# A shifted-tap mixer and a quantised convolution on one core: chunk 0 loaded on two queues, two of its frames normalised by ScalarE, and new orders on every engine

## The chip, the cores and the metric

The kernel runs on 1 core of one Trainium2 chip. The metric is the time of one execution on the device, in microseconds (us). Before the change three runs took 102.02, 106.86 and 109.68; the median is 106.86. A further execution was recorded by the profiler and took 102.44.

The engines are TensorE (PE; its weight loads are PEld), VectorE (DVE), ScalarE (ACT), GpSimd (POOL) and SyncE (SP). Each takes its instructions in the order of the program and waits at an instruction until its semaphores allow it. SP, ACT and POOL can start transfers (DMA).

## What is computed

The input x holds 32 frames (4 clips of 8) of 128 channels by 14 by 14, in float32. Two stages follow each other, each added to its input:

```python
x = x + _L0_conv_ref(_gn(x), L0_conv_W_weight)
x = x + _L1_conv_ref(_gn(x), L1_conv_weight, L1_conv_bias, L1_conv_delta, L1_conv_coded)
```

`_gn` is a normalisation of each frame over groups of 4 channels. The first stage computes, for every pixel of every frame, 4 heads of 5 weights (a product with a 20 by 128 matrix, then a softmax over the 5), and sums the frame and its 4 predecessors in the clip with these weights, each head for its 32 channels:

```python
w_logits = jnp.einsum('tbc,oc->tbo', xt, W_weight).reshape(T, B, H, K)
weights = jax.nn.softmax(w_logits, axis=-1)
win = windows.reshape(T, B, H, R, K)
out = jnp.einsum('tbhrk,tbhk->tbhr', win, weights).reshape(T, B, c)
```

The second stage rounds its normalised input to steps of 2**delta (one delta for 16 channels), clips it, and convolves it with a 3 by 3 kernel of 128 by 128 channels and padding 1; a bias is added.

## The kernel before

The 32 frames are 8 chunks of 4: the first half of each of the 4 clips (chunks 0 to 3), then the second halves (chunks 4 to 7). A chunk lies in SBUF as 128 channels by 4 times 196 pixels. It passes through these steps; names are those of the functions.

- **Load** (L248): one transfer of 392 KB a chunk, all issued by SP, with the convolution weights after chunk 3. ScalarE issues four small loads ahead of its work: the 20 by 128 tap weights, delta, coded and bias.
- **First normalisation.** `statistics(0, c, pair)` (VectorE, L998) takes mean and variance of two frames; `squared_means` (ScalarE L576, for chunk 0 VectorE L1006) squares the means; `moments` (TensorE L299) averages over the groups of 4 channels; `negative_mean`, `negative_square`, `deviation_squares` and `variance` (VectorE, L1016 to L1034) follow, each waiting for the one before; `inverse_deviation` (GpSimd L820) raises to the power -1/2, `shift` (L837) makes the offset. Chunks 0 and 1 are batches of their own, chunks 2 and 3, 4 and 5, 6 and 7 go together. `normalise` then writes g, frame by frame: on ScalarE (L569), except for chunk 0, whose four frames VectorE writes (L1046).
- **Tap weights.** `token_logits` (TensorE L317, eight matmuls in pairs of passes a chunk), the softmax (`taps_maximum`, `shifted_logits`, `taps_sum`, `sum_reciprocal`, `probabilities` on VectorE, `exponentials` on ScalarE), a split into a high and a low part (`high_parts` ScalarE L603, `low_parts` VectorE L1080), `turn_probabilities` (TensorE L330) and `take_rows` (ScalarE L608).
- **Taps.** `spread_tap` (TensorE L348) spreads the weights of one tap over the channels; `product(c, j)` (VectorE L1096) multiplies them with a shifted g. For a chunk's own tap `own_tap` (ScalarE L635) first adds the chunk's standard deviation, which brings in the residual x; this product, `product(c, 1)` in chunks 0 to 3, is written straight to x1. `add_tap` (GpSimd L868) adds the other products to x1, one after the other, and the first addition of a chunk waits for the own-tap product.
- **Second normalisation.** The same statistics, moments and powers on x1, a batch for each chunk, with `scale` (GpSimd L828) for the step; `scaled` (ScalarE L616) and `quantise` (L626) round two frames to integers.
- **Convolution** (TensorE L358): for two frames 9 offsets by two parts of the weights, 18 steps into one PSUM bank; 36 steps a chunk, 288 in all. `finish` (VectorE L1117) adds bias and x1, SP stores two frames at a time (L256).

The order is written out by hand, a list of calls for each engine; nothing else decides it. TensorE's list cuts the convolution into pieces, `convolve(n)` for n steps, with the other matmuls between them. `keep_warm(n, bank)` (L364) multiplies zeros. Tables at the top (L36 to L41) tell which waits the shared PSUM areas need in that order, and which frames VectorE normalises. Of the parameters two matter here: `is_general` guards branches that these inputs do not take, and the flag for it comes from VectorE (`general_flag`, L1139).

## Time and profile before

| | us |
|---|---|
| three runs | 102.02, 106.86, 109.68 |
| median | 106.86 |
| the profiled execution | 102.44 |
| its span, first to last instruction | 100.7 |

| engine | busy us | share of the span |
|---|---|---|
| TensorE, matmul | 92.9 | 92% |
| VectorE | 79.6 | 79% |
| GpSimd | 62.8 | 62% |
| ScalarE | 59.0 | 59% |

Busy time is summed over the whole span, and the stages of this kernel differ, so the shares alone do not name what sets the end. The chain of work that ended last is put together by the profile backwards from the last instruction; it lies 67% on TensorE and 18% on VectorE. Matmuls overlap their successors, so TensorE's busy time is an upper measure. A row such as "x_sb" can mean x or x1, whose buffers share a name there.

### The profile page before, as it was taken

Reading aid. Unit: us, or ns where it says so; the run is one execution under the profiler, and the core shown is the slowest. Engines: PE = TensorE matmul, PEld = TensorE weight load, DVE = VectorE, ACT = ScalarE, POOL = GpSimd, SP = SyncE. Lnnn points to the kernel's source line nnn. Section 1 sums busy time; section 2 is a strip of 40 time slices with the busy share of each in tenths; the row PEclk is TensorE's granted clock in tenths of the full one; section 3 lists DMA queues with packets and bytes.
Section 4 is the critical chain, followed back from the end, with each engine's and each line's share of the span. In section 5 each row is a group of like instructions: output and inputs, shape, how many; then the busy total and the mean of one; then the engine's idle time right before and its main releaser. Section 6 shows DMA issues by size and latency. Waiting matters only on the chain.

```text
span 100.7 us, 1925 instructions
## 1 busy us (share of the span) xinstructions
PE 92.9 (92%) x600; PEld 82.8 (82%) x603; DVE 79.6 (79%) x228; ACT 59.0 (59%) x153; POOL 62.8 (62%) x81
## 2 busy tenths in 40 slices
PE   5997998998599999999999999999999999999960
PEld 1345776484298999999999999999999999999950
DVE  1489999999988999999779986899879899322220
ACT  0400297798969879978690899353627638182000
POOL 5217665297098978899789799779977870410000
PEclk9999999999999999999999999999999999999999
DMA  2999940000000000202220022002010412220122
GB/s 31 301 332 377 336 138 3 7 0 0 0 0 3 3 7 0 80 0 86 80 80 0 7 80 80 3 0 85 31 50 0 137 32 80 83 83 24 59 80 80
DMA packets 8785, 7.19 MB, mean 71 GB/s; under 512 B 431, under 2 KB 8644, under 8 KB 8772
## 3 DMA queue, kind: packets, MB, share of 16 engines
q1 hardware_dynamic: 8592, 6.91, 21.7%
q8 instruction: 7, 0.11, 0.5%
q10 hardware_dynamic: 180, 0.11, 0.4%
q14 instruction: 6, 0.05, 0.1%
HBM read 3.81 MB, written 3.21 MB: 70 GB/s over the span
## 4 chain that ended last, share of the span: by engine, by line
PE 67%; DVE 18%; DMA 5%; POOL 3%; ACT 2%; issue 1%; SPq 0%; DVEq 0%; POOLq 0%
PE conv_ps L358 50%; PE tap_ps L348 9%; DVE st L998 6%; PE front_ps L317 5%; DMA x_sb<-in_x_dram 5%; POOL x_sb L868 3%; PE turn_ps L330 2%; DVE w_lo L1146 2%; DVE g_sb L1046 1%; ACT u_int L616 1%; PE turn_ps L299 1%; DVE rc L1068 1%; DVE x_sb L1096 1%; DVE front_ps L1073 1%; DVE parts L1080 1%
## 5 line engine op out<-in xcount | busy, mean ns | idle before, releaser
L358 PE MATMUL conv_ps<-q,w_hi 128*128 128x364 f32 (+1 forms) x144 | 48.7, 338 | 0.2 <-ACT q L626 0.2
L358 PE MATMUL conv_ps<-q,w_lo 128*128 128x364 f32 (+1 forms) x144 | 48.5, 337 | 0.0
L868 POOL TENSOR_TENSOR x_sb<-x_sb,prod 128x784 f32<-128x784 f32 (+3 forms) x26 | 38.6, 1486 | 6.5 <-DVE prod L1096 4.4
L358 PEld LDWEIGHTS conv_ps<-q,w_hi 128*128 128x128 f32 x144 | 27.3, 189 | 0.2 <-ACT q L626 0.2
L358 PEld LDWEIGHTS conv_ps<-q,w_lo 128*128 128x128 f32 x144 | 27.3, 189 | 0.0
L820 POOL TENSOR_TENSOR rstd<-ve,neg_half 128x4 f32<-128x4 f32 (+1 forms) x13 | 15.1, 1161 | 16.2 <-DVE ve L1034 16.2
L1096 DVE TENSOR_TENSOR prod<-g_sb,tap_ps 128x784 f32<-128x784 f32 (+3 forms) x28 | 22.0, 786 | 0.5 <-ACT tap_ps L635 0.2
L616 ACT ACTIVATE u_int<-x_sb,sh,scl 128x196 int32<-128x196 f32 x32 | 16.2, 557 | 7.3 <-POOL sh L837 7.3
L998 DVE BATCH_NORM_STATS2 st<-x_sb 128x6 f32<-128x392 f32 x32 | 17.4, 566 | 2.1 <-DMA x_sb<-in_x_dram 1.9
L1117 DVE SCALAR_TENSOR_TENSOR x_sb<-conv_ps,bias_mean,x_sb 128x196 f32<-128x196 f32 x32 | 11.8, 409 | 8.3 <-PE conv_ps L358 8.3
L348 PE MATMUL tap_ps<-rows,sel 128*128 128x392 f32 (+1 forms) x64 | 17.7, 355 | 0.3 <-issue 0.3
L317 PEld LDWEIGHTS front_ps<-wd_t,g_sb 128*98 128x98 f32 x128 | 14.2, 166 | 2.5 <-DVE parts L1080 1.5
L317 PE MATMUL front_ps<-wd_t,g_sb 128*98 128x20 f32 x128 | 14.0, 231 | 0.5 <-DVE g_sb L1046 0.2
L569 ACT ACTIVATE g_sb<-x_sb,sh,rstd 128x196 f32<-128x196 f32 x28 | 14.4, 545 | 0.0
L635 ACT ACTIVATE tap_ps<-tap_ps,std 128x196 f32<-128x196 f32 x32 | 11.6, 397 | 4.5 <-PE tap_ps L348 4.5
L348 PEld LDWEIGHTS tap_ps<-rows,sel 128*128 128x128 f32 x64 | 11.2, 190 | 1.3 <-issue 0.6
L364 PE MATMUL tap_ps<-warm 128*128 128x512 bf16 x32 | 10.9, 448 | 1.3 <-DVE warm L959 1.3
L1096 DVE TENSOR_TENSOR x_sb<-g_sb,tap_ps 128x784 f32<-128x784 f32 x8 | 7.7, 967 | 2.7 <-PE tap_ps L348 2.7
L576 ACT ACTIVATE st<-st 128x4 f32<-128x4 f32 (+1 forms) x12 | 2.5, 210 | 11.6 <-DVE st L998 11.5
L626 ACT CAST q<-u_int 128x392 fp32r<-128x392 int32 x16 | 8.3, 516 | 0.2
L299 PEld LDWEIGHTS turn_ps<-st,avg 128*128 128x128 f32 x26 | 4.4, 196 | 3.5 <-ACT st L576 3.2
L364 PEld LDWEIGHTS tap_ps<-warm 128*128 128x128 bf16 x33 | 3.7, 125 | 3.6 <-issue 1.6
(72 smaller groups left out, 77.9 us busy)
## 6 DMA issues: line engine op xcount, KB each, us to landing
x_sb<-in_x_dram SPq DMA_DIRECT2D x8, 392.0 KB, 6.7
out_dram<-x_sb SPq DMA_DIRECT2D x15, 196.0 KB, 2.5
wc_raw<-in_L_conv_weight_dram SPq DMA_DIRECT2D x1, 576.0 KB, 6.8
out_dram<-x_sb SPq DMA_DIRECT2D x1, 98.0 KB, 1.9
out_dram<-x_sb ACTq DMA_DIRECT2D x1, 98.0 KB, 2.1
wd_raw<-in_L_conv_W_weight_dram ACTq DMA_DIRECT2D x1, 10.0 KB
delta_row<-in_L_conv_delta_dram ACTq DMA_DIRECT2D x1, 0.0 KB
coded_row<-in_L_conv_coded_dram ACTq DMA_DIRECT2D x1, 0.0 KB
```

The source lines that it names most:

```text
L317: mm = pe.matmul(logits[:, o:o + NL], tokens, wd_t[:], start=True, stop=True)
L348: mm = pe.matmul(tap_buffer(c, j)[:, 2 * q + p:2 * q + 2, 0:PX], sel[:, q, k, :], rows[c % 2][:, p:2, :], start=True, stop=True)
L358: return pe.matmul(o, weights[:, dy * KS + dx, :], q[:, pair, r0 + dy - 1:r1 + dy - 1, c0 + 2 * (dx - 1):c1 + 2 * (dx - 1)], **flags)
L364: pe.matmul(bank, warm[:, 0:P], warm[:], start=True, stop=True)
L569: act.activation(cols(g_sb, c, i, PX), cols(x_sb, c, i, PX), ACT.Identity, bias=column(sh[0], c, i), scale=column(rstd[0], c, i)).then_inc ...
L616: op = act.activation(of_pair(u_int[i // 2][:], i % 2), cols(x1_sb, c, i, PX), ACT.Identity, bias=column(sh[1], c, i), scale=column(scl, c ...
L635: op = act.activation(t, t, ACT.Identity, bias=column(std, c, i))
L820: pool.tensor_tensor(frames_of(rstd[g], g, b), frames_of(ve[g], g, b), neg_half[:, 0:HB * len(BATCHES[g][b])], ALU.pow).then_inc(rstd_read ...
L868: pool.tensor_tensor(xs, xs, product_buffer(c, j)[:, f * PX:CW], ALU.add).then_inc(added, 1)
L998: op = dve.bn_stats(st[g][:, i:i + 2, :].rearrange("p i s -> p (i s)"), frames)
L1096: dve.tensor_tensor(dst[:, f:HB, :], frames, tap_buffer(c, j)[:, f:HB, 0:PX], ALU.mult).then_inc(prod_ready, 1)
L1117: op = dve.scalar_tensor_tensor(xs, of_pair(conv_ps[pair][:, 0:PAIR], i % 2), column(bias_mean, c, i), xs, ALU.add, ALU.add)
```

## The change

Five things change; every computed value stays the same but for which engine computes it.

1. SP's first transfer carries only the first two frames of chunk 0. ScalarE issues the transfer of its last two frames, as the first of its five, with a semaphore of its own (`x_in_rest`), on which the second statistic of chunk 0 waits.
2. VectorE normalises frames 0 and 1 of chunk 0, ScalarE frames 2 and 3.
3. The call lists of TensorE, ScalarE, GpSimd and VectorE are in a new order.
4. TensorE has 48 matmuls of `keep_warm` instead of 50, and the pieces of the convolution are cut differently.
5. The tables of waits follow the new order.

```diff
-ROWS_BEFORE_MOMENTS = [[0, 0, 0, 1, 2], [2, 4, 5, 5, 6, 7, 8, 8]]
+ROWS_BEFORE_MOMENTS = [[0, 0, 0, 1, 2], [2, 3, 5, 5, 6, 7, 8, 8]]
-MOMENTS_BEFORE_TURN = [(3, 0), (4, 0), (5, 1), (5, 1), (5, 2), (5, 4), (5, 5), (5, 6)]
-
-NORMALISED_BY_VECTOR = [(0, 0), (0, 1), (0, 2), (0, 3)]
+MOMENTS_BEFORE_TURN = [(3, 0), (4, 0), (5, 1), (5, 2), (5, 2), (5, 4), (5, 5), (5, 6)]
+
+NORMALISED_BY_VECTOR = [(0, 0), (0, 1)]
...
         def _(sp):
             for c in range(CH):
-                sp.dma_start(images(cols(x_sb, c)), x_d[:, ORDER[c] * HB:(ORDER[c] + 1) * HB, :]).then_inc(x_in[c], 16)
+                n = HB // 2 if c == 0 else HB
+                sp.dma_start(images(cols(x_sb, c, 0, n * PX)),
+                             x_d[:, ORDER[c] * HB:ORDER[c] * HB + n, :]).then_inc(x_in[c], 16)
...
         def _(act):
+            act.dma_start(images(cols(x_sb, 0, 2, PAIR)), x_d[:, ORDER[0] * HB + 2:(ORDER[0] + 1) * HB, :]).then_inc(
+                x_in_rest, 16)
             act.dma_start(wd_raw[:], w_dyn).then_inc(wd_in, 16)
...
             squared_means(0, 1)
+            normalise(0, 2, 4)
             squared_means(0, 2)
             exponentials(0)
+            normalise(1, 0, 2)
+            high_parts(0)
             high_weights(0)
-            high_parts(0)
-            normalise(1, 0, 4)
+            normalise(1, 2, 4)
+            mean_and_bias(0)
...
                 if g == 0:
-                    dve.wait_ge(x_in[c], 16)
+                    dve.wait_ge(x_in_rest if c == 0 and pair else x_in[c], 16)
...
             warm_zeros()
-            averaging_matrix()
             statistics(0, 0, 0)
             statistics(0, 0, 1)
+            averaging_matrix()
             squared_means(0, 0)
-            tap_weights()
-            expanded_rows()
             statistics(0, 1, 0)
...
             statistics(0, 1, 1)
+            tap_weights()
+            expanded_rows()
             statistics(0, 2, 0)
```

The lists are shown at three places, as the instructions stand in a row on an engine; a number behind a name tells buffers of that name apart.

VectorE, around the own-tap product of chunk 0 (the row that writes x1_sb) before; st0 are statistics of x, here of the first pair of chunk 6 and, behind the product, of its second pair:

```order
L1096 TENSOR_TENSOR prod0_0<-g_sb,tap_ps1 128x588
L1073 TENSOR_TENSOR front_ps<-front_ps,rc 98x160
L1034 SCALAR_TENSOR_TENSOR ve0<-turn_ps,dev0 128x8
L998 BN_STATS st0<-x_sb 128x6
L1139 TENSOR_SCALAR general<-conv_ps0 1x1
L1080 TENSOR_TENSOR parts1<-front_ps,parts1 98x8x20
L1096 TENSOR_TENSOR x1_sb<-g_sb,tap_ps0 128x784
L998 BN_STATS st0<-x_sb 128x6
```

The same place now; the two statistics ahead of the products are of chunk 6's second pair and of chunk 7's first, and a statistic of chunk 6's first pair stands further ahead:

```order
L1073 TENSOR_TENSOR front_ps<-front_ps,rc 98x160
L1028 SCALAR_TENSOR_TENSOR dev0<-turn_ps,nmsq0 128x8
L998 BN_STATS st0<-x_sb 128x6
L1080 TENSOR_TENSOR parts1<-front_ps,parts1 98x8x20
L1034 SCALAR_TENSOR_TENSOR ve0<-turn_ps,dev0 128x8
L998 BN_STATS st0<-x_sb 128x6
L1096 TENSOR_TENSOR prod0_0<-g_sb,tap_ps1 128x588
L1096 TENSOR_TENSOR x1_sb<-g_sb,tap_ps0 128x784
```

The two products now follow each other, the general flag is gone from ahead of them, and one statistic more stands directly ahead.

GpSimd, around the additions of chunk 3 (x1_sb with prod1) before; rstd1, scl and sh1 are the second normalisation of chunks 1 and 2, sh0 the first of chunks 6 and 7:

```order
L820 TENSOR_TENSOR rstd1<-ve1,neg_half 128x4
L828 TENSOR_TENSOR scl<-rstd1,rstep_row 128x4
L837 TENSOR_TENSOR sh1<-nm1,scl 128x4
L837 TENSOR_TENSOR sh0<-nm0,rstd0 128x8
L868 TENSOR_TENSOR x1_sb<-x1_sb,prod1_0 128x588
L868 TENSOR_TENSOR x1_sb<-x1_sb,prod1_1 128x392
L820 TENSOR_TENSOR rstd1<-ve1,neg_half 128x4
```

The same place now, up to chunk 3's second addition; the rows from L842 to L842 are a branch for general inputs, which is not taken:

```order
L837 TENSOR_TENSOR sh1<-nm1,scl 128x4
L868 TENSOR_TENSOR x1_sb<-x1_sb,prod1_0 128x588
L820 TENSOR_TENSOR rstd0<-ve0,neg_half 128x8
L842 COMPARE_AND_BRANCH
L849 TENSOR_SCALAR u_sb<-x1_sb,scl,sh1 128x196 x2
L852 TENSOR_SCALAR q_full<-u_sb 128x392
L854 TENSOR_SCALAR q_full<-q_full,q_bot,q_top 128x392
L856 CAST q1<-q_full 128x392
L858 TENSOR_TENSOR q_lo1<-q_full,q1 128x392
L842 UNCONDITIONAL_BRANCH
L837 TENSOR_TENSOR sh0<-nm0,rstd0 128x8
L868 TENSOR_TENSOR x1_sb<-x1_sb,prod1_1 128x392
```

The power of the last batch of the first normalisation (rstd0) has moved from ahead of chunk 2's additions to between chunk 3's first and second, with its shift.

TensorE, around the moments of chunk 1 in the second normalisation (turn_ps from st1) before:

```order
L358 MATMUL conv_ps0<-q0,w_lo 128x364
L348 MATMUL tap_ps1<-rows1,sel 128x196
L348 MATMUL tap_ps1<-rows1,sel 128x2x196
L358 MATMUL conv_ps0<-q0,w_hi 128x13x26
L299 MATMUL turn_ps<-st1,avg 128x12
```

And now:

```order
L351 MATMUL tap_ps1<-rows0,sel 128x2x196
L361 MATMUL conv_ps0<-q0,w_hi 128x13x26
L320 MATMUL front_ps<-wd_t,g_sb 98x20 x6
L302 MATMUL turn_ps<-st1,avg 128x12
L361 MATMUL conv_ps0<-q0,w_lo 128x13x26
```

Before, 15 steps of the convolution stand ahead of these moments, now 9.

## Rows read from the trace of the kernel before

**Rows 1.** Busy time by stage; columns: stretch, length, engines (instructions), granted clock, DMA.

```profile
0.00:3.99 3.99, 2.73 (x7) 1.05 (x8) 0.50 (x2) 1.28 (x1) 2.10 (x16) 1.00 0.53 146
3.99:20.20 16.21, 14.96 (x96) 9.07 (x94) 15.67 (x63) 7.37 (x22) 7.74 (x12) 1.00 0.64 201
20.20:30.78 10.58, 8.69 (x67) 6.63 (x68) 9.97 (x31) 9.21 (x24) 7.04 (x10) 1.00 0.00 0
30.78:97.36 66.58, 66.54 (x434) 66.07 (x434) 52.67 (x133) 41.09 (x108) 45.90 (x45) 1.00 0.15 47
97.36:100.70 3.34, 0.00 (x0) 0.00 (x0) 0.74 (x2) 0.00 (x0) 0.00 (x0) 1.00 0.19 60
```

**Rows 2.** Chain of waits in order of time; columns: start, length, engine, what.

```profile
9.41 0.29 DVE g_sb L1046
...
13.61 0.22 DVE parts L1080
...
17.62 0.09 DVE std L1040
...
19.36 0.48 DVE st L998
19.85 0.05 DVE general L1139
...
20.24 0.95 DVE x_sb L1096
...
21.26 1.44 POOL x_sb L868
...
27.31 0.16 DVE ve L1034
...
34.27 0.28 PE front_ps L317 x4
...
86.05 11.28 PE conv_ps L358 x66
```

**Rows 3.** VectorE in time, opening; columns: start, length, line, operation, [idle before].

```profile
2.20 0.23 DVE L964 COPY avg<-avg_s 128x128 f32<-128x128 f32 x1 [1.00 <-POOL avg_s L780]
3.99 1.05 DVE L998 BATCH_NORM_STATS2 st<-x_sb 128x6 f32<-128x392 f32 x2 [1.57 <-DMA x_sb<-in_x_dram]
...
5.15 0.17 DVE L970 COPY wd_t<-front_ps 128x20 f32<-128x20 f32 x1
...
5.38 0.21 DVE L978 TENSOR_SCALAR small_rows<-coded_row 1x128 f32<-1x128 int32 x1
5.89 0.57 DVE L998 BATCH_NORM_STATS2 st<-x_sb 128x6 f32<-128x392 f32 x1 [0.31 <-DMA x_sb<-in_x_dram]
```

**Rows 4.** ScalarE in order of time, the same columns.

```profile
11.05 0.21 ACT L576 ACTIVATE st<-st 128x8 f32<-128x8 f32 x1 [3.22 <-DVE st L998]
...
13.29 1.88 ACT L569 ACTIVATE g_sb<-x_sb,sh,rstd 128x196 f32<-128x196 f32 x4
```

**Rows 5.** GpSimd in order of time, the same columns.

```profile
8.30 0.20 POOL L837 TENSOR_TENSOR sh<-nm,rstd 128x4 f32<-128x4 f32 x1
...
29.08 3.37 POOL L868 TENSOR_TENSOR x_sb<-x_sb,prod 128x588 f32<-128x588 f32 x3
32.41 1.65 POOL L820 TENSOR_TENSOR rstd<-ve,neg_half 128x8 f32<-128x8 f32 x1
...
44.35 0.20 POOL L837 TENSOR_TENSOR sh<-nm,scl 128x4 f32<-128x4 f32 x1
```

**Rows 6.** The page's 40 slices of the span: what the DMA engines moved.

```profile
GB/s 31 301 332 377 336 138 3 7 0 0 0 0 3 3 7 0 80 0 86 80 80 0 7 80 80 3 0 85 31 50 0 137 32 80 83 83 24 59 80 80
```

**Rows 7.** VectorE, ScalarE and TensorE in order of time, behind the first convolution.

```profile
34.08 1.05 DVE L998 BATCH_NORM_STATS2 st<-x_sb 128x6 f32<-128x392 f32 x2
...
46.79 0.50 ACT L626 CAST q<-u_int 128x392 fp32r<-128x392 int32 x1
...
50.26 0.34 PE L358 MATMUL conv_ps<-q,w_hi 128*128 128x392 f32 x1
```

549 lines of the change are left out of this document (270 added, 279 removed).

## Prediction, made before the changed kernel was run

> **What bounds the kernel now.** I read the times first, then the busy time by stage, then the chain of waits, then VectorE, ScalarE and GpSimd in order of time. The stages [rows 1] show two kernels in one. From 30.78 to 97.36 TensorE is busy 66.54 of 66.58 us: it convolves, and fits the taps, the logits and the moments of later chunks in between, and by these rows there is no idle time to win in it. Ahead of it, from 3.99 to 20.20, VectorE is busy 15.67 of 16.21. From 20.20 to 30.78 it is still busy 9.97 of 10.58, but here the chain [rows 2] leaves it: it goes from the product of the first chunk's own tap (20.24, 0.95) over GpSimd's three additions (the first is 1.44) back to the statistics, to the variance at 27.31, and over GpSimd and ScalarE to the first convolution. So the run ends at the moment of the first convolution, plus 66.6, plus the waits that TensorE then meets, plus 3.34 behind it. The granted clock is 1.00 in every stage.
>
> The profiled execution took 102.44 us: a span of 100.70 and 1.74 around it. The sum below is against 102.44. That is 4.42 below the median of the three runs shown (106.86) and 0.42 above the lowest (102.02); what made the other two longer is in no row, and only the range takes it in.
>
> **The change, part by part.**
>
> *What TensorE has to do.* The convolution steps are 288 before and after, and ahead of the first of them stand the same pieces: logits of chunks 0 to 3, three turnings, the taps up to the second of chunk 2, the moments up to the first of the second group. Behind it, then, is the same work too: 0.
>
> *VectorE ahead of the first own-tap product.* GpSimd's additions cannot start before that product ends. What stands ahead of it on VectorE is on the path, and what stands behind it runs beside some 3.4 us of additions. The order of the instructions gives the difference.
> - Two frames less to normalise, 0.29 each [rows 2]: -0.58.
> - The reciprocal of chunk 1's deviations (0.09) and the general flag (0.05) are now behind it [rows 2]: -0.14.
> - Two statistics, of chunk 6's second pair and of chunk 7's first, 0.48 each [rows 2], were behind it and are now ahead: +0.96.
> - The tap weights and the two expanded rows. Before, they ran from 5.15 to 5.59, while VectorE waited for chunk 1 of x, which came at 5.89 [rows 3]. Now they stand behind chunk 1's second statistic, where VectorE has no wait: +0.44. The averaging matrix (0.23) takes their place in the wait and costs nothing while chunk 1 comes no sooner than it did; without that cover it costs 0.23.
> - Sum: +0.68.
>
> *ScalarE's two frames.* ScalarE is idle for 3.22 up to 11.05 [rows 4], and chunk 0's shift is there at 8.50 [rows 5], so two frames of about 0.47 (1.88 for four [rows 4]) fit into idle time: 0 for them. But ScalarE now also normalises two frames of chunk 1 before it takes the high parts of the first probabilities, and VectorE's low parts wait for those. No row has such a wait. Its bounds are 0 and 0.94 (the two frames); I take 0.1, near the lower one, since VectorE has 0.96 of statistics moved into that very place.
>
> The Trainium skill, on the page "ScalarE: Activation LUTs" under "Rules for kernel authors", wants add and mul on VectorE and not on ScalarE, because VectorE takes less time per element. The rows agree on the speed (0.29 against 0.47 a frame) and not on the cost: by the rule alone the move would cost 0.36 where I count a gain of 0.58, and the sum would be 104.3.
>
> *The first chunk on two queues.* VectorE waited for chunk 0 until 3.99, and for chunk 1 until 5.89, idle for 0.31 ahead of the latter [rows 3]. A gain on chunk 0 alone is worth nothing, since the path then goes through chunk 1. For chunk 1 the bounds are -0.54 (the idle 0.31, and the 0.23 that now stands in the wait) and +0.60 (ScalarE's half, 0.2 MB at 332 GB/s [rows 6], goes ahead of it on the shared engines without any of it having been saved on SP). SP has half a chunk less ahead of it, and ScalarE's half shares the way: I take 0, between the ends. The four small loads on ScalarE's queue now stand behind that half. The first that is needed is the tap weights', on TensorE behind the first moments and three warming matmuls, over 6; even 0.6 later than before they are there: 0.
>
> *From that product to the first convolution.* Three additions, two statistics, moments, four small steps, the power, scale and shift on GpSimd, two frames scaled and rounded: 9.6, from 21.19 to 30.78 [rows 1, 2]. The same pieces stand there in the change. Beside the additions VectorE has two statistics less and the second half of one softmax more, about as much: 0.
>
> So the first convolution comes at 30.78 + 0.68 + 0.1 = 31.6.
>
> *Waits in TensorE's stage.* The moments of chunk 1 (second group) stood behind 15 convolution steps and stand behind 9 now. They need three additions (29.08 to 32.45 [rows 5]), two statistics (1.05, at 34.08 [rows 7]) and ScalarE's squares (0.21 [rows 4]). The additions ended 1.67 behind the first convolution; with nothing between, the squares are there 1.67 + 1.05 + 0.21 = 2.93 behind it, with the steps between engines 3.1. TensorE gets there after 9 steps of 0.17 (66 in 11.28 [rows 2]), four logit pieces of 0.28 [rows 2] and a tap: about 2.85. I take a wait of 0.2; its bounds are 0, if VectorE is quick, and 1.7, if the statistics stand as far behind the first convolution as now (34.08 + 1.05 + 0.21 is 4.56 behind it, less 2.85).
>
> Sum: 102.44 + 0.68 + 0.1 + 0.2 = **103.4**, 1.0 (0.9%) longer. With the three bounded terms at their lower ends it is 102.6; with one of them at its upper end and the others as taken, 104.0 to 104.9.
>
> **The rivals.**
>
> *1. VectorE's total decides, not the order.* If the stretch of additions has room, only what stands ahead of the variance at 27.31 counts. There the two lists differ by the two frames (-0.58), one low part (+0.22) and one reciprocal (+0.09) [rows 2]; with the +0.44 that is +0.17. If chunk 1 also comes 0.54 sooner, and no moments wait, the time is 102.1, and 101.7 if the 0.44 finds a wait to hide in. For it: VectorE is nearly full up to 30.78 [rows 1]. Against it: the chain goes over GpSimd's additions, not over VectorE's other work. The Trainium skill's page "DMA: Bandwidth & Descriptors", under "Issuing engines are not separate DMA queues", says that a second issuing engine saves only the time of issuing; by that chunk 1 would stay where it is, and no run here shows it yet. Chance 0.25, of which 0.1 goes beyond -2%, where much in the early stage comes sooner at once.
>
> *2. Slower: GpSimd and ScalarE are late for chunk 2.* The power of the last batch of the first group (1.65 at 32.41) and its shift (0.20) now stand between chunk 3's first and second addition, ahead of the second group's shift of chunk 2, which came at 44.35 [rows 5]. Chunk 2's first rounding then ran from 46.79 to 47.29, and TensorE got to it at 50.26 [rows 7]: 2.97 to spare. GpSimd takes 1.85 of that. ScalarE now has four pieces more between that shift and that rounding, some 1.6 at 0.4 each (an estimate from the 0.47 a frame [rows 4]). VectorE does two statistics (1.05) ahead of chunk 3's first products, for which GpSimd waits. Together 4.5, or 1.5 more than there is to spare: TensorE would wait 1.5, and the time would be 104.9. It decides from 2.97 on. Against it: some of these run beside each other, and GpSimd, idle for 20.7 of TensorE's 66.58 [rows 1], can take some up. Chance 0.25.
>
> *3. The two queues and the two frames do nothing, and the waits only trade places*: 102.4. Chance 0.1.
>
> My forecast has 0.4.
>
> **How the numbers follow.** 2% of 102.44 is 2.05, about what a measurement of this kernel can tell from no change. Faster by more: the tail of the first rival, and what I have overlooked in a front of a hundred small steps, 0.14. Slower by more: the second rival and a little beyond my own upper end, 0.26. Within: 0.6. The likeliest case by itself gives 102.6 to 104.5. The range goes down to 101.0, past the first rival, and up to 107.8, because the middle of the three runs shown is 106.86 and the same 1.0 on it gives 107.9.
>
> **What would show it.** Right: the own-tap product of chunk 0 starts about 0.7 later than 20.24; the three additions follow it without a gap; the first convolution is at 31 to 32; TensorE is busy behind that for 66.5, with a wait of some tenths ahead of the second group's moments of chunk 1; ScalarE's two frames of chunk 0 stand near 8.5. Wrong: a first convolution ahead of 30.78 (then chunk 1 came sooner or VectorE found room), chunk 1's first statistic well off 5.89, or a wait of over 1 at the first step of chunk 2. A granted clock under 1.00 in any stage would be outside of all of this.

## The result, and the profile after

The changed kernel took 102.97 us (median of 20 runs, 102.31 to 107.45), the kernel before, beside it, 104.25 (20 runs, 101.92 to 109.68). Both medians hold executions in which TensorE's granted clock was lowered; the comparison leaves these out and gives a ratio of 1.0051, with a 95% interval of 1.0026 to 1.0075. So the changed kernel is 0.5 us slower, which is within 2%. A second comparison on another occasion (the run `e0_after`) gave 1.0055 (1.001 to 1.0101). Forecast were 103.4 and 1.0 us slower.

The rows below are of that second run, whose profiled execution had the granted clock at 1.00 throughout and took 102.58: a span of 100.85, where the kernel before had 100.70.

By stage, as in [rows 1]:

```profile
0.00:3.78 3.78, 2.52 (x6) 0.89 (x7) 0.27 (x1) 0.88 (x1) 2.10 (x16) 1.00 0.50 136
3.78:20.19 16.41, 15.09 (x102) 9.70 (x101) 15.95 (x62) 9.87 (x27) 7.90 (x12) 1.00 0.64 203
20.19:30.52 10.33, 8.87 (x63) 6.18 (x61) 9.79 (x33) 8.45 (x23) 6.83 (x10) 1.00 0.00 0
30.52:97.48 66.96, 66.92 (x435) 66.05 (x434) 52.54 (x129) 41.37 (x107) 45.97 (x45) 1.00 0.15 47
97.48:100.85 3.37, 0.00 (x0) 0.00 (x0) 0.75 (x2) 0.00 (x0) 0.00 (x0) 1.00 0.19 60
```

The first convolution did not move to 31.6; it comes at 30.52, 0.26 sooner than before. The time is lost behind it: the stage of TensorE is 66.96 long and was 66.58.

VectorE in the front (columns as in [rows 3]):

```profile
3.78 1.05 DVE L998 BATCH_NORM_STATS2 st<-x_sb 128x6 f32<-128x392 f32 x2 [2.58 <-DMA x_sb<-in_x_dram]
5.30 0.58 DVE L998 BATCH_NORM_STATS2 st<-x_sb 128x6 f32<-128x392 f32 x1 [0.27 <-DMA x_sb<-in_x_dram]
...
17.32 0.34 DVE L1146 SCALAR_TENSOR_TENSOR w_lo<-tap_ps,step,w_hi 128x128 fp32r<-128x128 f32 x1
...
19.53 0.75 DVE L1096 TENSOR_TENSOR prod<-g_sb,tap_ps 128x588 f32<-128x588 f32 x1
20.19 0.96 DVE L1096 TENSOR_TENSOR x_sb<-g_sb,tap_ps 128x784 f32<-128x784 f32 x1
```

TensorE's first taps and ScalarE's `own_tap` of chunk 0, in the same execution:

```profile
17.76 0.89 PE L351 MATMUL tap_ps<-rows,sel 128*128 128x196 f32 x4 [0.89 <-issue]
```

```profile
18.74 1.34 ACT L633 ACTIVATE tap_ps<-tap_ps,std 128x196 f32<-128x196 f32 x4
```

The same places in the kernel before, on VectorE, TensorE and ScalarE:

```profile
17.21 0.34 DVE L1146 SCALAR_TENSOR_TENSOR w_lo<-tap_ps,step,w_hi 128x128 fp32r<-128x128 f32 x1
...
20.20 0.97 DVE L1096 TENSOR_TENSOR x_sb<-g_sb,tap_ps 128x784 f32<-128x784 f32 x1
```

```profile
17.65 0.89 PE L348 MATMUL tap_ps<-rows,sel 128*128 128x196 f32 x4 [0.33 <-issue]
```

```profile
18.63 1.03 ACT L635 ACTIVATE tap_ps<-tap_ps,std 128x196 f32<-128x196 f32 x3 [0.53 <-PE tap_ps L348]
...
19.75 0.42 ACT L635 ACTIVATE tap_ps<-tap_ps,std 128x196 f32<-128x196 f32 x1
```

Chunk 1's first statistic comes at 5.30 instead of 5.89. The own-tap product starts at 20.19, where the kernel before has it at 20.20 in order of time (20.24 in the chain [rows 2]). Read from the product backwards, the engines hand on like this: the product at 20.19 follows ScalarE's `own_tap`, which ends at 20.08; that starts 0.98 behind the taps on TensorE (17.76); and these start 0.44 behind the start of the third `low_weights` on VectorE (17.32), which still reads the PSUM area (tap_ps) that the taps are written to; the first `spread_tap` waits for its semaphore (`wlo_ready`). In the kernel before the same three steps stand at 17.21, 17.65 and 18.63, and `own_tap` ends at 20.17. Read this way, VectorE is on the path up to the third `low_weights`, not up to the product; an experiment below puts that to the test.

At the first step of chunk 6 TensorE waits. The changed kernel, then the kernel before:

```profile
84.25 0.33 PE L361 MATMUL conv_ps<-q,w_hi 128*128 128x338 f32 x1
84.42 0.33 PE L361 MATMUL conv_ps<-q,w_lo 128*128 128x338 f32 x1
84.78 0.45 PE L361 MATMUL conv_ps<-q,w_hi 128*128 128x392 f32 x1
```

```profile
84.37 0.33 PE L358 MATMUL conv_ps<-q,w_hi 128*128 128x338 f32 x1
84.54 0.33 PE L358 MATMUL conv_ps<-q,w_lo 128*128 128x338 f32 x1
84.70 0.34 PE L358 MATMUL conv_ps<-q,w_hi 128*128 128x392 f32 x1
```

A row's own time does not show this (matmuls overlap); the distance of the starts does. It is 0.36 against 0.16, so 0.2 of waiting, for a rounding on ScalarE:

```profile
84.20 0.52 ACT L624 CAST q<-u_int 128x392 fp32r<-128x392 int32 x1
```

### The profile page after: what moved, and what is told of

Read it like the earlier page. It is cut to its first block, busy times and chain, and to the rows that moved or that the text cites. A ratio compares the mean times of both kernels' runs of the same rounds, so it can differ in the third digit from the quotient of the medians.

```text
span 102.3 us, 1927 instructions
## 1 busy us (share of the span) xinstructions
PE 94.4 (92%) x599; PEld 83.7 (82%) x601; DVE 79.3 (78%) x226; ACT 60.5 (59%) x155; POOL 62.9 (62%) x81
## 4 chain that ended last, share of the span: by engine, by line
PE 65%; DVE 14%; POOL 7%; DMA 6%; issue 2%; ACT 1%; SPq 1%; DVEq 0%; POOLq 0%
PE conv_ps L361 42%; PE tap_ps L351 8%; PE front_ps L320 7%; DMA x_sb<-in_x_dram 6%; POOL x_sb L868 5%; DVE st L998 3%; DVE prod L1096 3%; PE tap_ps L367 3%; PE conv_ps L286 2%; DVE x_sb L1096 2%; PE turn_ps L333 2%; PE turn_ps L302 1%; POOL rstd L820 1%; POOL scl L828 1%; DVE mx L1052 1%
## 5 line engine op out<-in xcount | busy, mean ns | idle before, releaser
L614 ACT ACTIVATE u_int<-x_sb,sh,scl 128x196 int32<-128x196 f32 x32 | 16.6, 558 | 6.6 <-POOL sh L837 6.5
L351 PE MATMUL tap_ps<-rows,sel 128*128 128x392 f32 (+1 forms) x64 | 17.4, 352 | 1.9 <-issue 0.8
L567 ACT ACTIVATE g_sb<-x_sb,sh,rstd 128x196 f32<-128x196 f32 x30 | 15.5, 545 | 2.8 <-POOL sh L837 2.8
L320 PE MATMUL front_ps<-wd_t,g_sb 128*98 128x20 f32 x128 | 13.5, 234 | 0.6 <-DVE g_sb L1046 0.3
L367 PE MATMUL tap_ps<-warm 128*128 128x512 bf16 x31 | 10.3, 460 | 1.5 <-DVE warm L959 1.3
```

Of the source, the lines that this page charges most:

```text
L320: mm = pe.matmul(logits[:, o:o + NL], tokens, wd_t[:], start=True, stop=True)
L351: mm = pe.matmul(tap_buffer(c, j)[:, 2 * q + p:2 * q + 2, 0:PX], sel[:, q, k, :], rows[c % 2][:, p:2, :], start=True, stop=True)
L367: pe.matmul(bank, warm[:, 0:P], warm[:], start=True, stop=True)
L567: act.activation(cols(g_sb, c, i, PX), cols(x_sb, c, i, PX), ACT.Identity, bias=column(sh[0], c, i), scale=column(rstd[0], c, i)).then_inc ...
L614: op = act.activation(of_pair(u_int[i // 2][:], i % 2), cols(x1_sb, c, i, PX), ACT.Identity, bias=column(sh[1], c, i), scale=column(scl, c ...
```

## The experiments

Times are ratios to the kernel before, run beside each kernel, with 95% intervals; first statistic, low parts and product mean chunk 1's first statistic, the third `low_weights` and chunk 0's own-tap product on VectorE.

### The changed kernel again

> The changed kernel once more, for a profile beside those of the other three and a timed comparison with the kernel before. Theory A (mine: the place of chunk 0's own-tap product on VectorE sets the first convolution, one to one): the product starts 0.5 to 0.9 later than 20.24, the first convolution 0.5 to 0.9 later than 30.78, the time is 0.5 us (0.5%) longer than before. Theory B (the loads decide: ScalarE's half ahead of the four small loads puts these among the chunks of x, one DMA engine falls about 1 us behind, and VectorE waits for chunks 2 and 4): the product is as late as under A, but the idle of VectorE on loads up to 12 us is larger than before, in four waits and not in two.

Measured: above. Of theory A the 0.5% came, but not its reason: the product is no later and the first convolution is sooner. Theory B falls for this execution: VectorE waits for loads twice, as before. But in the changed kernel's first profiled execution it waited two times more, for chunks 2 and 4:

```profile
7.77 0.58 DVE L998 BATCH_NORM_STATS2 st<-x_sb 128x6 f32<-128x392 f32 x1 [0.57 <-DMA x_sb<-in_x_dram]
...
11.71 0.57 DVE L998 BATCH_NORM_STATS2 st<-x_sb 128x6 f32<-128x392 f32 x1 [0.44 <-DMA x_sb<-in_x_dram]
```

The rate of the DMA engines from 0 to 16 us, in 40 slices of 0.4, shows why. That first execution, then the second one:

```profile
GB/s 0 0 0 0 33 141 302 355 357 361 365 261 245 325 364 349 296 376 437 404 383 350 341 360 347 349 335 331 339 331 335 335 269 102 22 22 10 0 0 0
```

```profile
GB/s 0 0 0 0 24 80 308 355 357 357 357 247 227 284 359 359 325 328 450 432 373 357 366 351 337 351 341 324 341 329 333 341 316 198 26 0 0 0 0 0
```

Sixteen engines move some 340 GB/s, 21 each. The 22 GB/s at the end of the first line is about what one engine moves (an estimate from these rates), still at work a microsecond after the others; in the second line there is next to nothing of that. In the first execution the third `low_weights` came at 18.98 and the first convolution at 32.17, where the granted clock was lowered as well (0.50 from 12 to 14). The split does not make it: `e3_whole`, below, has no split and a wait for chunk 4.

### The own-tap product

```diff
+            low_parts(1)
+            variance(0, 3)
+            product(0, 0)
+            product(0, 1)
+            taps_maximum(2)
             statistics(0, 6, 1)
-            low_parts(1)
-            variance(0, 3)
+            shifted_logits(2)
+            product(0, 2)
             statistics(0, 7, 0)
-            product(0, 0)
-            product(0, 1)
-            taps_maximum(2)
             statistics(0, 7, 1)
-            shifted_logits(2)
-            product(0, 2)
```

> The changed kernel with the two statistics that stand ahead of chunk 0's first two products put behind them on VectorE, as in the kernel before. Theory A (the recorded forecast: what stands ahead of the own-tap product on VectorE decides, and these two are worth 0.96): the product starts 0.9 to 1.0 sooner than 20.19, the first convolution up to as much sooner than 30.52. Theory C (the product waits for ScalarE's own_tap, 18.74 to 20.08 in the changed kernel; that waits for the tap's matmuls at 17.76, and these for the third low parts of the weights, 17.32 to 17.66, to leave the PSUM area they share): the product starts at 20.1, 0.1 sooner, with VectorE idle ahead of it, and the two statistics, now behind it, delay the third product and the first convolution by up to 0.7.

VectorE:

```profile
19.10 0.76 DVE L1096 TENSOR_TENSOR prod<-g_sb,tap_ps 128x588 f32<-128x588 f32 x1
20.26 0.97 DVE L1096 TENSOR_TENSOR x_sb<-g_sb,tap_ps 128x784 f32<-128x784 f32 x1 [0.40 <-ACT tap_ps L633]
```

The two statistics are gone from ahead of the products, and the product still starts at 20.26, behind 0.40 of idle time that ScalarE's `own_tap` ends. Theory C holds, and the 0.96 of the recorded sum did not delay the product at all. Behind this point the granted clock fell (0.55 from 24 to 26), so its time says nothing on the order.

The next kernel moves what theory C names, on VectorE and on ScalarE (the diff is against the one above):

```diff
             taps_maximum(1)
-            statistics(0, 6, 0)
             shifted_logits(1)
             low_weights(1)
+            low_weights(2)
             taps_sum(1)
             negative_mean(0, 3)
-            low_weights(2)
+            statistics(0, 6, 0)
...
-            normalise(2, 0, 3)
+            normalise(2, 0, 2)
+            own_tap(0, 0, 1)
             high_parts(1)
-            own_tap(0, 0, 4)
-            normalise(2, 3, 4)
+            own_tap(0, 1, 4)
+            normalise(2, 2, 4)
```

> The same as the run with the products first, and two more moves: on VectorE the third low parts of the weights ahead of the softmax's sum and one statistic, on ScalarE own_tap of chunk 0 ahead of the third frame of chunk 2. Theory A: on VectorE the same work stands ahead of the own-tap product less one place, so it starts where it does with the products first (19.2 to 19.3 by that theory), and these moves change nothing. Theory C: the low parts start at 16.6, the tap's matmuls at 17.05, own_tap at 18.0, and the product at 19.5 to 19.7, 0.5 to 0.7 sooner than in the changed kernel, where the run with the products first has it at 20.1.

VectorE:

```profile
11.44 0.57 DVE L999 BATCH_NORM_STATS2 st<-x_sb 128x6 f32<-128x392 f32 x1 [0.33 <-DMA x_sb<-in_x_dram]
...
17.17 0.34 DVE L1147 SCALAR_TENSOR_TENSOR w_lo<-tap_ps,step,w_hi 128x128 fp32r<-128x128 f32 x1
...
20.27 0.96 DVE L1097 TENSOR_TENSOR x_sb<-g_sb,tap_ps 128x784 f32<-128x784 f32 x1
```

A miss for both numbers: low parts at 17.17 and not 16.6 (0.33 went into a wait for chunk 4, and ScalarE's third `high_weights`, which they need, ended only at 16.96), the product at 20.27. The hand-over held (taps at 17.61, 0.44 behind), the gain did not come: ScalarE took the high parts (18.95) between the first and the other frames of `own_tap`, which so ended at 20.17. The time is 1.0216 (1.0134 to 1.0297); two of its three compared executions had a mean clock of 0.98, the third, at 1.00, took 104.34. In the profiled execution the clock was 0.50 from 28 to 32 and the first convolution came at 34.80; where the third lost its time no run shows.

### The split and the small loads

```diff
-                n = HB // 2 if c == 0 else HB
-                sp.dma_start(images(cols(x_sb, c, 0, n * PX)),
-                             x_d[:, ORDER[c] * HB:ORDER[c] * HB + n, :]).then_inc(x_in[c], 16)
+                sp.dma_start(images(cols(x_sb, c)), x_d[:, ORDER[c] * HB:(ORDER[c] + 1) * HB, :]).then_inc(x_in[c], 16)
...
-            act.dma_start(images(cols(x_sb, 0, 2, PAIR)), x_d[:, ORDER[0] * HB + 2:(ORDER[0] + 1) * HB, :]).then_inc(
-                x_in_rest, 16)
```

> The changed kernel with chunk 0 loaded by SP alone, as before; the new orders and the two frames on ScalarE stay. Theory A: chunk 1 comes 0.7 later than in the changed kernel and VectorE has nothing to do instead, so the product and the first convolution come 0.5 to 0.7 later than in the changed kernel, the time is 1.0 to 1.2 us (1.0 to 1.2%) longer than that of the kernel before. Theory B: chunk 1's 0.7 is lost, but the waits for chunks 2 and 4 (0.57 and 0.44) go; the time stays within 0.3 us of the changed kernel's.

First statistic at 6.21, low parts at 18.54, first convolution at 31.72, 1.2 later than in the changed kernel: the first statistic is 0.91 later, and a wait for chunk 4 (0.34) was still there. The time, 1.0063 (1.0025 to 1.0101), cannot be told from the changed kernel's 1.0055. The profile speaks for A, the time for B's number but not for its reason; it does not settle what the split is worth.

The split alone, in the old orders, was run twice:

```diff
-                sp.dma_start(images(cols(x_sb, c)), x_d[:, ORDER[c] * HB:(ORDER[c] + 1) * HB, :]).then_inc(x_in[c], 16)
+                n = HB // 2 if c == 0 else HB
+                sp.dma_start(images(cols(x_sb, c, 0, n * PX)),
+                             x_d[:, ORDER[c] * HB:ORDER[c] * HB + n, :]).then_inc(x_in[c], 16)
...
+            act.dma_start(images(cols(x_sb, 0, 2, PAIR)), x_d[:, ORDER[0] * HB + 2:(ORDER[0] + 1) * HB, :]).then_inc(
+                x_in_rest, 16)
```

> The kernel before with one part of the change alone: chunk 0 on two queues; all orders and the four frames on VectorE as before. Theory A: the first statistic of chunk 1 comes 0.5 to 0.7 sooner than 5.89, so everything on VectorE behind it does, as far as no other wait takes it back; the own-tap product 0.3 sooner than 20.24, the time 0.3 us (0.3%) shorter. Theory B: chunks 2 and 4 of x land about 1 us later than before, VectorE waits for them, and of the 0.7 nothing is left or less: the product at 20.2 to 20.8, the time 0 to 0.6 us longer.

In the first run one DMA engine was behind (a wait of 1.16 for chunk 2), chunk 1's first statistic came at 5.79, and there is no ratio.

> The kernel before with chunk 0 on two queues, once more: in the first look at it one of the 16 DMA engines was 1.8 us behind the others from chunk 2 on, so it did not tell what the split is worth. Theory C (what stands on VectorE from chunk 1's first statistic to the third low parts of the weights decides, so a chunk 1 that comes 0.6 sooner brings all of the front 0.6 forward): first statistic of chunk 1 at 5.3, the low parts at 16.6, the first convolution at 30.2, time 0.6 us (0.6%) shorter than before. Theory D (the next chunks come no sooner, VectorE then waits for chunk 2 and 4 instead, the more so where a DMA engine is behind): chunk 2's first statistic waits, the low parts come at 17.0 to 17.4 or later, the time is as before or up to 0.5% longer.

1.0064 (1.0018 to 1.011): slower, by another cause than D's. VectorE:

```profile
5.38 0.21 DVE L980 COPY small_rows<-delta_row 1x128 f32<-1x128 f32 x1
6.50 0.21 DVE L983 TENSOR_SCALAR small_rows<-coded_row 1x128 f32<-1x128 int32 x1 [0.90 <-DMA coded_row<-in_L_conv_coded_dram]
6.64 0.56 DVE L1003 BATCH_NORM_STATS2 st<-x_sb 128x6 f32<-128x392 f32 x1
```

VectorE stands at the row of coded, whose load ScalarE now issues behind its half of chunk 0. In the kernel before that row is done at 5.59 [rows 3]. Chunk 1 is there, but its statistic comes at 6.64, 0.75 later than 5.89, and the first convolution at 31.52, 0.74 later. Both theories had the low parts (16.6, or 17.0 to 17.4) depend on x alone; they came at 17.95. In the changed kernel the rows stand behind chunk 1's second statistic and wait for nothing (7.08 in the chain of waits). So the 0.44 that I counted as a loss buys off this wait, and belongs to the split.

```diff
-            act.dma_start(images(cols(x_sb, 0, 2, PAIR)), x_d[:, ORDER[0] * HB + 2:(ORDER[0] + 1) * HB, :]).then_inc(
-                x_in_rest, 16)
             act.dma_start(wd_raw[:], w_dyn).then_inc(wd_in, 16)
...
             act.dma_start(small_rows[:, 2, :], bias.rearrange("(o c) -> o c", o=1)).then_inc(bias_in, 16)
+            act.dma_start(images(cols(x_sb, 0, 2, PAIR)), x_d[:, ORDER[0] * HB + 2:(ORDER[0] + 1) * HB, :]).then_inc(
+                x_in_rest, 16)
```

> The changed kernel with the four small loads issued by ScalarE ahead of its half of chunk 0, as they stand ahead of its work in the kernel before. Theory A: the second half of chunk 0 is issued some 1.4 us later (four issues, 2.34 less 0.82 on ScalarE's queue before), so its statistic and the first batch come up to 1 us later, and the time is 0.5 to 1.0 us longer than the changed kernel's. Theory B: no DMA engine falls behind, the waits for chunks 2 and 4 (0.57 and 0.44) are gone, and against a later second half up to 0.6 is won: the time is 0 to 0.6 us shorter than the changed kernel's.

```profile
3.56 0.57 DVE L998 BATCH_NORM_STATS2 st<-x_sb 128x6 f32<-128x392 f32 x1 [2.36 <-DMA x_sb<-in_x_dram]
7.49 0.57 DVE L998 BATCH_NORM_STATS2 st<-x_sb 128x6 f32<-128x392 f32 x1 [3.35 <-DMA x_sb<-in_x_dram]
```

Worse than either theory: chunk 0's second half, issued 1.5 later (2.34 instead of 0.82 on ScalarE's queue), comes 3.9 behind the first. All four executions took 106.11 or more, with the clock lowered.

### The frames

```diff
-NORMALISED_BY_VECTOR = [(0, 0), (0, 1), (0, 2), (0, 3)]
+NORMALISED_BY_VECTOR = [(0, 0), (0, 1)]
             squared_means(0, 1)
+            normalise(0, 2, 4)
-            normalise(0, 2, 3)
-            normalise(0, 3, 4)
```

> The kernel before with another part of the change alone: frames 2 and 3 of chunk 0 are normalised by ScalarE; loads and all other orders as before. Theory A: two frames of 0.29 less stand ahead of the own-tap product on VectorE: 0.58 sooner than 20.24, first convolution 0.5 to 0.6 sooner than 30.78, time 0.5% shorter. Theory C: the same two frames stand ahead of the third low parts of the weights (17.21), so these, the tap's matmuls (17.65) and own_tap (18.63) come 0.5 to 0.6 sooner too, and the product with them: the same 0.5%. Rival (ScalarE pays: 0.47 a frame, and the logits of chunk 0 wait for them): the logits' maximum comes no sooner than before, and the time is as before or up to 0.4 us longer.

The stretch on VectorE from the first statistic to the low parts, in the kernel before and here (columns as in [rows 1]):

```profile
5.89:17.21 11.32, 10.40 (x77) 7.11 (x76) 11.15 (x45) 5.03 (x14) 6.98 (x11) 1.00 0.75 243
```

```profile
5.60:16.85 11.25, 11.16 (x80) 7.64 (x80) 10.74 (x44) 5.97 (x16) 6.93 (x11) 1.00 0.74 242
```

VectorE is busy 0.41 less (the third number in a row) and the stretch is 0.07 shorter; the rest became idle time (0.29 of it a wait for TensorE ahead of the logits' maximum, at 10.56), because TensorE gives the second half of chunk 0's logits 0.90 behind the first either way (9.14 and 10.04 before, 8.84 and 9.74 here). The time is 0.9958 (0.9914 to 1.0003), between the forecast 0.5% and nothing.

The same edit the other way round, in the changed order:

```diff
-NORMALISED_BY_VECTOR = [(0, 0), (0, 1)]
+NORMALISED_BY_VECTOR = [(0, 0), (0, 1), (0, 2), (0, 3)]
-            normalise(0, 2, 4)
-            normalise(0, 0, 2)
+            normalise(0, 0, 4)
```

> The changed kernel with all four frames of chunk 0 normalised by VectorE again. In the run with the frames alone on ScalarE the stretch on VectorE from chunk 1's first statistic to the third low parts of the weights was 11.25 against 11.32: of the 0.58 that I had counted, 0.51 turned into waiting, since the second half of chunk 0's logits comes 0.9 behind the first on TensorE either way. Theory E (the frames are worth what VectorE has no wait for; in the changed order it is busy 11.84 of 12.02 in this stretch): here the stretch grows from 12.02 by 0.4 to 0.6, and the time by 0.4 to 0.6% over the changed kernel's. Theory F (the frames are worth next to nothing in any order): the stretch grows by up to 0.2 and the time stays within 0.2% of the changed kernel's.

The stretch in the changed kernel, and here:

```profile
5.30:17.32 12.02, 11.16 (x80) 7.39 (x80) 11.84 (x49) 6.75 (x19) 6.91 (x11) 1.00 0.74 239
```

```profile
5.41:18.41 13.00, 11.68 (x79) 7.44 (x79) 12.34 (x50) 5.75 (x16) 6.93 (x11) 1.00 0.67 218
```

0.98 longer, of which 0.46 is a wait for chunk 2 of x; that leaves 0.52, as theory E has it. The time is 1.0231 (1.0161 to 1.03), which is more than this, with a mean clock of 0.98 in three of its four compared executions; the fourth, at 1.00, took 103.81. What makes the rest of it was not measured.

The Trainium skill, "ScalarE: Activation LUTs", "Rules for kernel authors", wants such an add and mul on VectorE. The rows agree on the time of a frame (0.29 on VectorE, 0.47 on ScalarE), but the measurement decides against the rule here: the move to ScalarE is worth 0.52 where VectorE is full, and 0.07 where it is not.

### The late wait

```diff
             spread_tap(7, 0)
-            convolve(6)
+            convolve(2)
             spread_tap(7, 1)
-            convolve(5)
+            convolve(9)
```

> The changed kernel with one call moved on TensorE: the second tap of chunk 7 behind 2 convolution steps from its first instead of 6. In the changed kernel's profile the first step of chunk 6 stands 0.36 behind the step ahead of it, where steps of its size follow each other in 0.16 to 0.18: some 0.2 of waiting that the kernel before does not have. Theory A (the late wait is real and comes from there: this tap's matmuls at 75.47, its product at 75.87, GpSimd's additions to 80.82 and, behind them, the power for chunk 6): all of these come 0.3 to 0.45 sooner, the step follows in 0.17, and the time is 0.2 us (0.2%) shorter than the changed kernel's, 0.3% longer than that of the kernel before. Rival (the additions are late because GpSimd is full ahead of them): the power starts at 80.6 or later and the 0.36 stays.

TensorE at the first step of chunk 6, and GpSimd's power for it:

```profile
86.67 0.33 PE L361 MATMUL conv_ps<-q,w_hi 128*128 128x338 f32 x1
86.83 0.33 PE L361 MATMUL conv_ps<-q,w_lo 128*128 128x338 f32 x1
87.00 0.34 PE L361 MATMUL conv_ps<-q,w_hi 128*128 128x392 f32 x1
```

```profile
82.77 1.01 POOL L820 TENSOR_TENSOR rstd<-ve,neg_half 128x4 f32<-128x4 f32 x1
```

The distance is 0.17 again. This execution's first convolution stands at 32.94 (its front had a lowered clock), 2.42 later than in the changed kernel; less that, the power starts at 80.35 instead of 80.79. The 0.44 is also what GpSimd in the changed kernel stood idle for a product ahead of the last two additions before that power (76.92), and here it has no such wait. Theory A holds: the second tap of chunk 7 was late, and with it a product, GpSimd's additions, the power and the rounding. The time is 0.9996 (0.9963 to 1.003).

### Put together

The change without its orders, the diffs of `e1_split` and `e2_frames` together:

> The kernel before with chunk 0 on two queues and frames 2 and 3 of chunk 0 on ScalarE: the change without its orders. Theory C: 0.6 from the sooner chunk 1 and a little (0.1 to 0.3) from the frames; first convolution at 29.9 to 30.2, time 0.6 to 0.8% shorter than before. Theory D: as with the split alone, the sooner chunk 1 is lost in waits for the next chunks; what remains is the frames' part, 0 to 0.4% shorter. If orders are the cause of the changed kernel's 0.5%, both theories have this kernel 0.5% or more faster than the changed one.

The row of coded waited again (until 6.09, 0.59 of it idle), the first statistic came at 6.23, and only one of six executions (102.72) had a mean clock of 1.00, so there is no ratio. So the rows were moved, and TensorE's order with them:

```diff
             tap_weights()
-            expanded_rows()
...
             statistics(0, 1, 1)
+            expanded_rows()
...
-            keep_warm(3, first_bank)
-            small_transposes()
-            keep_warm(2, first_bank)
+            keep_warm(4, first_bank)
             moments(0, 1)
+            small_transposes()
```

> The kernel before with chunk 0 on two queues and two frames on ScalarE, and one thing more: the two expanded rows of delta and coded stand on VectorE behind chunk 1's second statistic (in the changed kernel they do too, with the tap weights), and TensorE takes chunk 0-1's moments ahead of the small transposes that read these rows. In the two runs with the split and the old orders VectorE stood at the expanded row of coded until 6.50 and 6.09, 0.90 and 0.59 of waiting for this small load, which is issued behind ScalarE's half of chunk 0, while chunk 1 of x was there at 5.2; chunk 1's first statistic came at 6.64 and 6.23, later than the 5.89 of the kernel before. Theory G (that wait is the split's whole cost): the statistic comes at 5.2 to 5.4, no wait for a small load is left, the third low parts of the weights come at 16.6 to 16.9, the first convolution at 30.2 to 30.5, and the time is 0.3 to 0.6% shorter than before. Rival H (the next chunks of x are then waited for, as in the changed kernel's first profile, or TensorE's moved moments make VectorE wait): the low parts come at 17.2 or later, and the time is as before or longer.

The first half of theory G came: the first statistic at 5.33, no wait for a small load. Then the clock fell; columns as in [rows 1]:

```profile
10.00:12.00 2.00, 2.00 (x13) 1.16 (x12) 1.70 (x6) 0.52 (x2) 1.23 (x2) 0.64 1.11 341
12.00:14.00 2.00, 1.78 (x9) 1.54 (x9) 1.45 (x8) 0.29 (x1) 1.64 (x3) 0.51 0.82 249
```

The low parts came at 18.34. All executions had a mean clock under 0.97, so their 1.0252 (1.013 to 1.0374) says nothing on the order. Then with six more `keep_warm` matmuls, five of them in the idle 1.41 ahead of `moments(1, 0)`:

```diff
             small_transposes()
-            keep_warm(3, first_bank)
+            keep_warm(4, first_bank)
...
-            keep_warm(1, conv_ps[1][:])
+            keep_warm(6, conv_ps[1][:])
             moments(1, 0)
```

> The run with the expanded rows behind chunk 1's second statistic, with six more dummy matmuls on TensorE: one ahead of chunk 0's logits and five ahead of the moments of x1's chunk 0, where TensorE was idle for 1.41; without them the granted clock was 0.5 to 0.64 from 10 to 14 us and 0.5 from 28 to 30. Theory G (the sooner chunk 1 carries through when TensorE's clock holds): clock 1.00 in the front, the third low parts of the weights at 16.6 to 16.9, the first convolution at 30.2 to 30.5, time 0.3 to 0.6% shorter than the kernel before. Rival K (the clock falls whatever fills the gaps, or the dummies themselves come in the way): clock under 1.00 again in the front, or the low parts at 17.2 or later; the time as before or longer.

0.9959 (0.9924 to 0.9994), as theory G has it. But the profiled execution does not show it: one DMA engine was behind (a wait of 1.17 for chunk 2), and the clock fell to 0.50 from 12 to 14, behind idle times of TensorE of 0.85 and 1.03. With six dummies more:

```diff
-            keep_warm(4, first_bank)
+            keep_warm(7, first_bank)
             moments(0, 1)
             small_transposes()
-            keep_warm(4, first_bank)
+            keep_warm(5, first_bank)
...
             moments(0, 3)
-            keep_warm(1, first_bank)
+            keep_warm(3, first_bank)
```

> The run with the expanded rows moved and six dummy matmuls more, with six further ones: three ahead of chunk 1's moments, one ahead of chunk 0's logits, two ahead of the first taps. Theory G (the sooner chunk 1 carries through): clock 1.00, chunk 1's first statistic at 5.2 to 5.4, the third low parts of the weights at 16.6 to 16.9 unless a DMA engine is behind, the first convolution at 30.2 to 30.5, the time 0.3 to 0.6% shorter than the kernel before. Rival K (the dummies come in the way of the moments and logits): the low parts at 17.2 or later, with VectorE waiting for TensorE ahead of the logits' maximum; the time as before or longer.

The clock held at 1.00 in the front, but here x was late already for chunk 1: VectorE waited 1.12 for it, until 6.36. Low parts at 18.00, first convolution at 31.58, time 1.0012 (0.9984 to 1.004). Theory G is not shown; nor is rival K, since 1.12 explains the lateness.

The changed kernel with the late tap moved and eight dummies (the texts below say seven; between the last taps two were added, not one) in TensorE's idle times of 0.89, 0.68 and 0.43, run on two occasions:

```diff
             moments(0, 3)
+            keep_warm(3, first_bank)
             spread_tap(0, 0)
...
+            keep_warm(3, conv_ps[1][:])
             spread_tap(1, 3)
+            keep_warm(2, conv_ps[1][:])
             spread_tap(2, 0)
             keep_warm(1, conv_ps[1][:])
```

> The changed kernel with the second tap of chunk 7 sooner (as in the run with the late tap moved) and seven more dummy matmuls on TensorE where it was idle: three behind the moments ahead of the first taps (0.89), three and one between the taps ahead of the first convolution (0.68 and 0.43). Theory G: the low parts, the taps and the first convolution come as in the changed kernel at a clock of 1.00 (17.3, 17.8, 30.5), chunk 6's first step follows without the 0.2, and the time is 0 to 0.4% shorter than the kernel before. Rival K: the dummies delay the taps behind them by up to 0.3 (each takes 0.2), the first convolution comes at 30.8 or later, and the time is 0 to 0.4% longer than the kernel before.

> The changed kernel with the second tap of chunk 7 sooner and seven more dummy matmuls, once more. Its profile had the first convolution at 30.52 and a span of 100.3, 0.4 under that of the kernel before. If this is what it does, the time is 0.1 to 0.4% shorter than the kernel before and 0.7 to 0.9% shorter than the changed kernel; if that execution was a lucky one, the time is within 0.1% of the kernel before.

0.9983 (0.9953 to 1.0013), and once more 1.0029 (0.9987 to 1.0071). First convolution at 30.52 and 30.62: the dummies delay nothing. At the first step of chunk 6 the distance is 0.16 in both profiles. From the first to the last step of the convolution it is 66.28 (30.52 to 96.80) and 66.30 (30.62 to 96.92), where the changed kernel has 66.62 (30.52 to 97.14) and the kernel before 66.21 (30.78 to 96.99); so the late tap cost 0.3. Against the kernel before it is the same; the span of 100.3 in its first profile belongs to a lucky execution. The medians over all its executions were 102.42 and 102.65 beside 102.87 and 103.10 of the kernel before, and its mean granted clock was 0.99 or more in 23 of 24, that of the kernel before in 25 of 45 beside them. Without the dummies it was so in 33 of 44 executions of the changed kernel (with and without the late tap moved), so the orders may have a part in it; in the kernel of `e12_rows_warm` six dummies went with 6 of 11. That the dummies are the cause is not shown. Only the run with six dummies has an interval below 1, by 0.0006 at its near end and from five executions; one such among thirteen intervals can be chance, so no version is shown to beat the kernel before.

## Why the prediction was right and wrong

The time lies in the stated range and the kernel is slower, as forecast; of the 1.0 that I had forecast half came, and from other places than the sum had it. Three steps failed. The term for chunk 1's landing, put at 0, measured -0.59. And the path was wrong: the own-tap product does not wait for what stands ahead of it on VectorE, but for ScalarE's `own_tap` and, through it, for the third `low_weights`. The third is TensorE's stage: 0.2 was put down for the moments of chunk 1, and it grew by 0.38, 0.3 of it from a late tap of chunk 7 that no term had. Two of the signs that the prediction itself names as wrong came: the first convolution ahead of 30.78 (30.52), and chunk 1's first statistic well off 5.89 (5.30).

| term | forecast | measured in the profile at clock 1.00 |
|---|---|---|
| chunk 1's landing | 0 (-0.54 to +0.60) | -0.59 (5.89 to 5.30) |
| order on VectorE | +0.68 | +0.70, to the third low parts (11.32 to 12.02) |
| ScalarE, a wait of chunk 0's `low_parts` | +0.1 | 0 (no such wait, in the row above) |
| third low parts to product | not in the sum | -0.12 (2.99 to 2.87) |
| product to first convolution | 0 | -0.25 (10.58 to 10.33) |
| waits in TensorE's stage | +0.2 | +0.38 (66.58 to 66.96) |
| behind it | 0 | +0.03 |
| sum | +1.0 | +0.15 |

SP issues chunk 1 at 1.30 in either kernel; from there to its landing, before and now:

```profile
1.30 4.57 DMA x_sb<-in_x_dram
```

```profile
1.30 3.98 DMA x_sb<-in_x_dram
```

The steps one by one:

- *The landing of chunk 1* is the term that was mis-sized. I saw the bounds, chose 0 between them, and the value lies just past the lower one. The Trainium skill, "DMA: Bandwidth & Descriptors", "Issuing engines are not separate DMA queues", would have had chunk 1 stay where it was, since its issue is no sooner; these two traces do not agree. Its statistic came at 5.16 to 5.43 in the executions with the split ahead of the small loads, where neither the row of coded nor a late DMA engine stood in front, and at 5.89, 5.60 and 6.21 without it. But at 5.60 (`e2_frames`) VectorE did not wait for it, so there it had landed sooner still; how much of the 0.59 the split makes, and how much that execution, is not shown, nor why. Rival 1 had about this value as its condition.
- *The order on VectorE* has the right size by luck, for the wrong reason. The 0.96 of the two statistics does not delay the product (`e7_products_first`). What counts is what stands ahead of the third low parts: the frames (-0.58), the tap weights and rows (+0.44), one statistic of chunk 6 (+0.48) and a softmax sum with a mean (+0.30), together +0.64 of the measured +0.70. I followed the chain of waits, which passed through the product, and did not ask what the product itself waits for: in the kernel before, too, it starts 0.03 behind the end of `own_tap`.
- *ScalarE's wait*: chunk 0's high parts end at 13.19, and VectorE, busy until then, takes the low parts at 13.22.
- *The frames* are worth 0.52 in the new order, close to the 0.58 counted, and 0.07 in the old, each from one profile.
- *The small loads*: "there in time: 0" is right for the changed kernel alone, since its order had made room for them. The prediction looks at the tap weights' load and not at that of coded.
- *TensorE's stage*: the moments wait, as forecast. Their matmuls start at 33.68, where the logits ahead (12 at 0.28 for 4, from 32.70) end at 33.54, so 0.14 for the 0.2 forecast (ScalarE's squares end at 33.50), and the step behind them comes a little late. With the late tap moved the same moments stand in the same place, and the convolution is only 0.07 to 0.09 longer than before; so the forecast wait is worth that at most. The late tap, worth 0.3, was in no step; I checked chunks 1 and 2 and took the rest of the new orders for harmless.
- *Rival 2* did not come, but nearly: chunk 2's first rounding now begins at 50.14 (46.79 before) and TensorE takes it up at 51.23, 0.58 behind its end, where 2.97 was to spare [rows 7].

What stays open: the profile's 0.15 is less than the timed 0.5. That execution took 102.58, less than most of its kind, and executions with a DMA engine behind lose up to 1.2 at a time to waits for x; which part of the other 0.35 is theirs was not measured. The kernel with the late tap moved measured 0.9996, 0.9983 and 1.0029 (the last two with dummies), all below the 1.0051 and 1.0055 of the changed kernel; that fits the 0.3 of that tap, but the intervals overlap. Nor is it settled that the split by itself gains anything.

## What to carry to other kernels

Follow the chain one step further than the instruction that it names: what does that one wait for, and which engine last touched the memory it is written to? Time freed on an engine counts only up to the next thing that it waits for, so price an edit in the order in which it will stand. And where a transfer is put at the head of a queue, list every small load behind it and who reads it first.

## What the runs showed of the hardware

- One of the 16 DMA engines (by the 22 GB/s of 340 at the end) can finish a microsecond behind the others, in one execution and not in the next of the same kernel: behind chunk 0, VectorE waited 0.27 for x in one execution of the changed kernel and 0.28, 0.57 and 0.44 in another; in other kernels up to 1.17.
- A load that is issued 1.5 later on a second queue can land 3.9 behind its sister (`e4_small_first`). In that time the DMA engines moved 344 GB/s, an estimated 1.35 MB, of which the load was 0.2; that the rest was SP's next chunks is not shown piece by piece.
- TensorE's granted clock went towards its lower level (0.50, 1.2 GHz of 2.4) ahead of the first convolution in nine of the eighteen profiled executions, after idle times of 0.85 and 1.03 in one case (`e12_rows_warm`) and after one of 0.18 in another (`e10_rows_later`); the kernel before kept 1.00 past idle times of 0.58 and 1.41. These rows give no rule for it. Dummy matmuls in three idle gaps, at no cost to the first convolution (30.52 and 30.62), went with a mean clock of 0.99 or more in 23 of 24 executions.
